# Expert rows of four visits turned by TensorE into PSUM, and the GELU output tiles in a ring of four

## The chip, the cores and the metric

The program runs on one core of a Trainium2 chip. Its engines work side by side and meet through semaphores: PE (TensorE) multiplies, DVE (VectorE) and ACT (ScalarE) do elementwise work and can read PSUM, POOL (GpSimd) does elementwise work in SBUF and issues the indirect DMAs (gathers and scatters by row numbers), SP issues the plain DMAs. The metric is the device time in microseconds of one execution. All times below are microseconds unless they say ns.

## The reference, cut to what matters

```python
x = x + tanh(g_xattn) * attention(layernorm(x), ctx)        # not touched by the change
# mixture of experts, 16 experts (E), D = 256, DFF = 1024, 64 slots for each batch and expert
affinity = sinkhorn(gate_logits / exp(log_temp))            # 6 rounds
gates, idx = top_k(affinity, 64)
expert_in = take_along_axis(layernorm(x), idx)              # (b, e, 64, D), b = 16
h = gelu(einsum('becd,edf->becf', expert_in, w1) + b1)      # tanh form of gelu
expert_out = einsum('becf,efd->becd', h, w2) + b2
out.at[b, idx].add(gates * expert_out)
x = x + tanh(g_ffn) * out
```

Every expert thus takes 16 x 64 = 1024 rows, in two halves of 512. The change touches only the last third of the program, in which the experts' work is done.

## The kernel before, in words

The span has two parts. Up to about 420 us the attention, the routing and some early expert work run; from 420 us on the function `experts` runs. Its work is a list of 248 steps, `ORDER`, and the number of a step in it is called its position q. A step is (expert e, half h, block m): 128 of the 1024 hidden units, for 512 rows. Half 1 of every expert, and both halves of the experts 4 to 15, are full steps; half 0 of the experts 0 to 3 (`RAW = 4`) already had its first product taken in the part before 420 us, kept in the tiles `stash`, so its steps lack the first product. Positions 0 to 55 are the mixed part: after four full steps, full steps (even q) and stash steps (odd q) take turns up to position 51, and the steps 52 to 55 are full. From position 56 on all steps are full. Each engine walks the list in the order of its code:

- PE at position q: `hidden_step(q)`, if the step is full, six matmuls of 512 columns into one of two banks `hidden_ps`; then `out_step(q - 2)`, twelve matmuls of 256 columns, which add the second product of the step two positions back into four banks (two named `first_bank`, two `out_ps`). `out_step(q)` waits until `h_lo` of q is there.
- ACT at position q: GELU from `hidden_ps` or from the stash into the tile `hidden`, then `h_hi`, the copy rounded to fp32r. Behind these come, where tables say so: `round_x` (the rounded copy `x_hi` of turned rows), `scale_out` (two tiles `o_rows`), and `split_w_hi` (the rounded copy of a weight tile for the next expert).
- DVE at position q: `h_lo` = hidden - h_hi; then, where tables say so, `add_b2` (`o_sum` = the four banks + b2), `split_x_lo` (`x_lo`, the rest of x after rounding), and `turn_blocks`.
- POOL at position q: `fetch_rows` (four gathers, for the visit two later), `split_w_lo` (`w_lo` = w_in - w_hi), `add_rows` (four scatters that add into the output).

A visit is one (expert, half) whose first product is taken in this part. Its gathered rows must be turned, so that D lies along the partitions. Visit 0 was turned before 420 us; before the change all others are turned by DVE, in 16 block transposes (`turn_blocks`) into the SBUF tile `xT`. The table `TURNS` says at which position ACT rounds each of the two halves k of a visit's turned rows (DVE takes `x_lo` one position later); `BLOCKS` places the transposes. `SPLITS` places the weight splits, in the mixed part on the odd positions. `SCALES` takes, for experts below 4, the first positions from the fourth after the end of an expert's half on that neither `SPLITS` nor `TURNS` uses; `ADDS` puts the four scatters of `add_rows` one position behind. So a change of `TURNS` also moves scales and scatters.

The rounding tiles `h_hi` and `h_lo` are in rings of four. The tile `hidden` is one of two, so that ACT, before the GELU of position q, waits for `h_lo` of q - 2:

```python
if q >= 2:
    act.wait_ge(h_done, q - 1)
```

## Time and profile before

| | us |
|---|---|
| median of 3 runs | 1125.41 (1124.38 to 1126.08) |
| the profiled execution, its own time | 1123.89 |
| its span, first to last instruction | 1122.1 |
| PE busy | 1067.2 (95%) |
| DVE busy | 791.1 (71%) |
| ACT busy | 705.7 (63%) |
| POOL busy | 681.0 (61%) |

The span is the profiler's, and some 1.8 us of the execution's own time lie around it. Matmuls overlap in the records, so a busy PE only says that PE always had a matmul in it. Idle time of an engine matters only where the engine that sets the end waits for it.

### The profile page before, as it was taken

How to read it: one execution, taken by the hardware profiler on the slowest of the kernel's cores; microseconds unless marked ns; L12 is line 12 of the kernel's file. 1: busy time of each engine (PE TensorE's matmuls, PEld its weight loads, DVE VectorE, ACT ScalarE, POOL GpSimd, SP SyncE). 2: the span in 40 equal slices, each digit the busy share in tenths (PEclk: the TensorE clock that was granted, in tenths of full speed). 3: DMA queues.
4: the chain of work that ended last, by engine and by line, in shares of the span. 5: the costliest groups of instructions: out<-in, count | busy, mean ns of one | idle time of the engine just before them, and what ended most of it. 6: DMA issues, size and time to landing. Idle time of an engine off the chain costs nothing.

```text
span 1122.1 us, 23991 instructions
## 1 busy us (share of the span) xinstructions
PE 1067.2 (95%) x9008; PEld 927.0 (83%) x9008; DVE 791.1 (71%) x1481; ACT 705.7 (63%) x1303; POOL 681.0 (61%) x665
## 2 busy tenths in 40 slices
PE   8999999999989878988999999999999999999996
PEld 7778788877777667887889989898898988998995
DVE  5556656578655658777788778877888778887852
ACT  3565666666524656776766666666666676666663
POOL 3234444433354854766867676777677777777654
PEclk9999999999989999999999999999999999999999
DMA  3122222212353322444535444444444444444333
GB/s 94 33 81 83 82 79 81 77 49 63 97 148 100 112 76 85 99 82 104 99 88 108 94 98 99 96 93 95 108 91 90 95 104 95 90 98 99 85 39 38
DMA packets 110322, 98.93 MB, mean 88 GB/s; under 512 B 12800, under 2 KB 104064, under 8 KB 110208
## 3 DMA queue, kind: packets, MB, share of 16 engines
q1 hardware_dynamic: 85632, 63.82, 19.2%
q0 software_dynamic: 24576, 33.57, 18.2%
q8 instruction: 73, 1.20, 0.4%
q14 instruction: 41, 0.34, 0.1%
HBM read 71.92 MB, written 25.43 MB: 87 GB/s over the span
## 4 chain that ended last, share of the span: by engine, by line
PE 34%; POOL 11%; issue 10%; DVE 4%; ACT 3%; POOLq 0%; ACTq 0%; DVEq 0%
PE ex_hidden_ps L1811 16%; PE first_bank L1819 9%; PE out_ps L1819 8%; POOL out_x L1687 5%; POOL x_rows L1676 3%; DVE h_lo L1782 3%; POOL w_lo L1668 3%; ACT hidden L1728 1%; DVE xT L1765 1%; ACT o_rows L1719 1%; ACT h_hi L1736 1%; ACT w_hi L1708 0%; DVE ex_x_lo L1753 0%; DVE o_sum L1775 0%; POOLq L1608 0%
## 5 line engine op out<-in xcount | busy, mean ns | idle before, releaser
L1782 DVE TENSOR_TENSOR h_lo<-hidden,h_hi 128x512 fp32r<-128x512 f32 x248 | 241.6, 976 | 146.0 <-ACT h_hi L1736 141.8
L1728 ACT ACTIVATE hidden<-ex_hidden_ps,consts 128x512 f32<-128x512 f32 x224 | 154.1, 688 | 193.3 <-PE ex_hidden_ps L1811 169.9
L1687 POOL DMA_INDIRECT out_x<-o_rows,slot_row x128 | 219.0, 1711 | 52.3 <-issue 33.3
L1668 POOL TENSOR_TENSOR w_lo<-w_in,w_hi 128x512 fp32r<-128x512 f32 x120 | 164.2, 1417 | 120.0 <-ACT w_hi L1708 117.6
L1765 DVE STREAM_TRANSPOSE xT<-x_rows 32x256 f32<-32x256 f32 x432 | 188.4, 436 | 15.1
L1811 PE MATMUL ex_hidden_ps<-ex_x_hi,w_hi 128*128 128x512 f32 x448 | 178.6, 399 | 2.6 <-POOL w_lo L1668 1.4
L1811 PE MATMUL ex_hidden_ps<-ex_x_lo,w_hi 128*128 128x512 f32 x448 | 177.4, 396 | 0.0
L1811 PE MATMUL ex_hidden_ps<-ex_x_hi,w_lo 128*128 128x512 f32 x448 | 174.7, 390 | 0.0
L1736 ACT ACTIVATE h_hi<-hidden 128x512 fp32r<-128x512 f32 x248 | 157.0, 633 | 23.1 <-ACT hidden L1728 0.8
L1819 PE MATMUL out_ps<-w_hi,h_hi 128*128 128x256 f32 x512 | 145.9, 285 | 15.4 <-DVE h_lo L1782 15.4
L1819 PE MATMUL out_ps<-w_hi,h_lo 128*128 128x256 f32 x512 | 145.5, 284 | 0.0
L1819 PE MATMUL out_ps<-w_lo,h_hi 128*128 128x256 f32 x512 | 145.3, 284 | 0.0
L1819 PE MATMUL first_bank<-w_hi,h_hi 128*128 128x256 f32 x480 | 136.3, 284 | 0.5 <-DVE h_lo L1782 0.4
L1819 PE MATMUL first_bank<-w_hi,h_lo 128*128 128x256 f32 x480 | 136.2, 284 | 0.0
L1819 PE MATMUL first_bank<-w_lo,h_hi 128*128 128x256 f32 x480 | 136.1, 284 | 0.0
L1676 POOL DMA_INDIRECT x_rows<-x_scratch,slot_row x104 | 114.0, 1096 | 34.7 <-issue 30.9
L1226 DVE TENSOR_REDUCE neg_max<-first_bank 128x4 f32<-128x480 f32 x128 | 77.7, 649 | 70.7 <-PE first_bank L866 70.7
L1819 PEld LDWEIGHTS out_ps<-w_hi,h_hi 128*128 128x128 f32 x512 | 98.1, 192 | 24.3 <-DVE h_lo L1782 19.2
L663 ACT ACTIVATE probT<-score_ps 120x512 f32<-120x512 f32 x128 | 69.5, 595 | 54.1 <-PE score_ps L882 54.1
L1819 PEld LDWEIGHTS out_ps<-w_lo,h_hi 128*128 128x128 f32 x512 | 98.3, 192 | 4.5
L1811 PEld LDWEIGHTS ex_hidden_ps<-ex_x_hi,w_lo 128*128 128x128 f32 x448 | 84.5, 189 | 19.4
L1819 PEld LDWEIGHTS out_ps<-w_hi,h_lo 128*128 128x128 f32 x512 | 98.3, 192 | 0.0
(215 smaller groups left out, 2333.7 us busy)
## 6 DMA issues: line engine op xcount, KB each, us to landing
w_in<-in_w SPq DMA_DIRECT2D x272, 128.0 KB, 2.3
recip_rows<-slot_index_scratch SPq DMA_DIRECT2D x64, 128.0 KB, 2.7
x_in<-in_x SPq DMA_DIRECT2D x16, 256.0 KB, 2.8
x_scratch<-x SPq DMA_DIRECT2D x32, 128.0 KB, 1.7
out_x<-x_out SPq DMA_DIRECT2D x16, 256.0 KB, 2.4
x_rows<-x_scratch,slot_row POOLq DMA_INDIRECT x128, 2.8
recip_rows<-in_w SPq DMA_DIRECT2D x16, 128.0 KB, 2.3
b<-in_b SPq DMA_DIRECT2D x16, 128.0 KB, 3.2
```

The costliest lines, as they stand in the source:

```text
L663: act.activation(probT[h][:, j, :], score_ps[i][0:KC, :], ACT.Exp, scale=SCALE).then_inc(exp_done, 1)
L1226: dve.tensor_reduce(neg_max[t][:, j, :], max_ps[i][:, 0:G * KC].rearrange("p (g k) -> p g k", k=KC), AX, ALU.max, negate=True).then_inc(ma ...
L1668: pool.tensor_tensor(w_lo[e % 2][:, m, :], w_in[m % W_RING][:, :], w_hi[e % 2][:, m, :].bitcast(F32), ALU.subtract).then_inc(w_done, 1)
L1676: pool.indirect_dma_start(out=x_rows[n % 2][t][:, :], out_offset=None, in_=keep["x2_rows"], in_offset=bass.IndirectOffsetOnAxis(ap=slot_ro ...
L1687: pool.indirect_dma_start(out=dram["out"], out_offset=bass.IndirectOffsetOnAxis(ap=slot_row[:, e, TS * h + t:TS * h + t + 1], axis=0), in_ ...
L1719: act.activation(o_rows[h][t][:, :], o_sum[h][:, t * D:t * D + D], ACT.Copy, scale=consts[:, e, M + TS * h + t:M + TS * h + t + 1]).then_i ...
L1728: act.activation(hidden[q % 2][:, :], hidden_ps[f % 2][:, :], ACT.Gelu_apprx_tanh, bias=consts[:, e, m:m + 1]).then_inc(gelu_done, 1)
L1736: act.activation(h_hi[q % 4][:, :], hidden[q % 2][:, :], ACT.Copy).then_inc(h_hi_done, 1)
L1765: dve.transpose(dst[j, :, :, i], src[i, :, :, j]).then_inc(x_turned, 1)
L1782: dve.tensor_tensor(h_lo[q % 4][:, :], hidden[q % 2][:, :], h_hi[q % 4][:, :].bitcast(F32), ALU.subtract).then_inc(h_done, 1)
L1811: ins = pe.matmul(hidden_ps[f % 2][:, :], w[e % 2][:, m, d * P:d * P + P], x[n % 2][:, d, :], start=(i == 0), stop=(i == 3 * KD - 1))
L1819: ins = pe.matmul(out_ps[h][t // 2][:, (t % 2) * D:(t % 2) * D + D], x[q % 4][:, t * P:t * P + P], w[e % 2][:, m, D:2 * D], start=(m == 0 ...
```

## The change

Three things change. For the visits 1 to 4 (`BY_TENSOR = 4`) PE turns the rows: eight groups of four transposes of 128x128 against the identity, into two PSUM banks `xT_ps` that were free. PE issues a group behind `hidden_step(q)` and `out_step(q - 2)` of the position at which ACT rounds it; ACT and DVE read the bank instead of `xT`, and ACT waits for the group. The rounding of these visits moves to the visit's second and fourth step. And `hidden` gets two more buffers, in the dead tile `stash[0]`, so that ACT waits for `h_lo` of q - 4 instead of q - 2. Visits 5 to 27 are still turned by DVE.

```diff
+BY_TENSOR = RAW
...
         for k in range(KD):
-            rounds[at[first_round + k]] = (n + 1, k)
+            rounds[at[2 * k + 1 if n + 1 <= BY_TENSOR else 3 + k]] = (n + 1, k)
...
+        if n + 1 > BY_TENSOR:
...
+        hidden = sb2("hidden", [P, HS]) + [stash[0][:, r, :] for r in range(2)]
...
+        xT_ps = [bank(f"ex_xT_ps{k}") for k in range(KD)]
...
+        def turned(n, k):
+            if n <= BY_TENSOR:
+                return x_turned, KD * (n - 1) + k + 1
+            return blocks_turned, 4 * 4 * (n - BY_TENSOR)
+
+        def turned_rows(n, k):
+            return xT_ps[k][:, :] if n <= BY_TENSOR else xT[:, k, :]
...
             def round_x(n, k):
-                act.wait_ge(x_turned, 4 * 4 * n)
-                act.activation(x_hi[n % 2][:, k, :], xT[:, k, :], ACT.Copy).then_inc(x_hi_done, 1)
+                act.wait_ge(*turned(n, k))
+                act.activation(x_hi[n % 2][:, k, :], turned_rows(n, k), ACT.Copy).then_inc(x_hi_done, 1)
...
-                if q >= 2:
-                    act.wait_ge(h_done, q - 1)
+                if q >= 4:
+                    act.wait_ge(h_done, q - 3)
...
+            def turn_rows(n, k):
+                if k == 0:
+                    pe.wait_ge(rows_in[n % 2], 64 * (n // 2 + 1))
+                if n >= 2:
+                    pe.wait_ge(x_done, KD * (n - 2) + k + 1)
+                for t in range(TS):
+                    ins = pe.transpose(xT_ps[k][:, t * P:t * P + P], x_rows[n % 2][t][:, k * P:k * P + P], ident[:, :])
+                ins.then_inc(x_turned, 1)
...
                 if 2 <= q < len(ORDER) - HELD + 2:
                     out_step(q - 2)
+                if q in TURNS and TURNS[q][0] <= BY_TENSOR:
+                    turn_rows(*TURNS[q])
```

The order on the engines moves at three places. The groups of PE stand at the positions 1 and 3, 14 and 18, 30 and 34, 46 and 50.

DVE, from the first `h_lo` (position 0). Before:

```order
L1782 TENSOR_TENSOR h_lo0_7521<-hidden0_7515,h_hi0_7517 128x512
L1765 STREAM_TRANSPOSE xT_7525<-x_rows1_65 32x4x2x32 x4
L1782 TENSOR_TENSOR h_lo1_7522<-hidden1_7516,h_hi1_7518 128x512
L1775 TENSOR_TENSOR o_sum0_7528<-first_bank0,b20_7526 128x512
L1775 TENSOR_TENSOR o_sum0_7528<-first_bank1,b20_7526 128x512
L1765 STREAM_TRANSPOSE xT_7525<-x_rows1_65 32x4x2x32 x4
L1782 TENSOR_TENSOR h_lo2_7523<-hidden0_7515,h_hi2_7519 128x512
L1765 STREAM_TRANSPOSE xT_7525<-x_rows1_65 32x4x2x32 x4
```

And now, at the same place:

```order
L1786 TENSOR_TENSOR h_lo0_7521<-hidden0_7515,h_hi0_7517 128x512
L1786 TENSOR_TENSOR h_lo1_7522<-hidden1_7516,h_hi1_7518 128x512
L1779 TENSOR_TENSOR o_sum0_7528<-first_bank0,b20_7526 128x512
L1779 TENSOR_TENSOR o_sum0_7528<-first_bank1,b20_7526 128x512
L1786 TENSOR_TENSOR h_lo2_7523<-stash0_60,h_hi2_7519 128x512
L1758 TENSOR_TENSOR ex_x_lo1_69<-ex_xT_ps0,ex_x_hi1_67 128x512
```

The four transposes behind each `h_lo` are gone, `h_lo` of position 1 follows that of position 0 directly, and position 2 reads the third GELU buffer.

POOL, from position 28, with expert 2 in the mixed part: the gathers, the splits `w_lo` for expert 3, and the scatters `out_x` of expert 1, half 1. Before:

```order
L1676 DMA x_rows0_64<-x1_scratch,slot_row_53 128x256 x4
L1668 TENSOR_TENSOR w_lo1_71<-w_in0_56,w_hi1_70 128x512
L1668 TENSOR_TENSOR w_lo1_71<-w_in1_57,w_hi1_70 128x512
L1668 TENSOR_TENSOR w_lo1_71<-w_in2_58,w_hi1_70 128x512
L1687 DMA out_x<-o_rows10_7534,slot_row_53 4096x256
L1687 DMA out_x<-o_rows11_7535,slot_row_53 4096x256
L1687 DMA out_x<-o_rows12_7536,slot_row_53 4096x256
L1687 DMA out_x<-o_rows13_7537,slot_row_53 4096x256
L1668 TENSOR_TENSOR w_lo1_71<-w_in3_59,w_hi1_70 128x512
L1668 TENSOR_TENSOR w_lo1_71<-w_in0_56,w_hi1_70 128x512
L1668 TENSOR_TENSOR w_lo1_71<-w_in1_57,w_hi1_70 128x512
```

And now:

```order
L1681 DMA x_rows0_64<-x1_scratch,slot_row_53 128x256 x4
L1673 TENSOR_TENSOR w_lo1_71<-w_in0_56,w_hi1_70 128x512
L1673 TENSOR_TENSOR w_lo1_71<-w_in1_57,w_hi1_70 128x512
L1673 TENSOR_TENSOR w_lo1_71<-w_in2_58,w_hi1_70 128x512
L1673 TENSOR_TENSOR w_lo1_71<-w_in3_59,w_hi1_70 128x512
L1673 TENSOR_TENSOR w_lo1_71<-w_in0_56,w_hi1_70 128x512
L1692 DMA out_x<-o_rows10_7534,slot_row_53 4096x256
L1692 DMA out_x<-o_rows11_7535,slot_row_53 4096x256
L1692 DMA out_x<-o_rows12_7536,slot_row_53 4096x256
L1692 DMA out_x<-o_rows13_7537,slot_row_53 4096x256
L1673 TENSOR_TENSOR w_lo1_71<-w_in1_57,w_hi1_70 128x512
```

The scatters moved from position 34 to position 37, behind two more splits. The same happens at expert 3 (from 50 to 53) and at expert 1 (from 18 to 21); the very first scatters moved from 11 to 7, and those at 27 and 43 stay.

## Rows read from the trace of the kernel before

**Rows 1.** Stretches: busy time of PE, PEld, DVE, ACT, POOL; granted clock; DMA share, GB/s.

```profile
420.36:562.31 141.95, 127.95 (x840) 116.34 (x841) 106.68 (x140) 101.00 (x174) 94.14 (x69) 0.98 0.43 94
...
600.00:1100.00 500.00, 498.57 (x3170) 451.46 (x3169) 388.18 (x600) 337.03 (x569) 360.09 (x255) 1.00 0.44 91
```

**Rows 2.** Who waited for whom, 420 to 562: total, times, longest.

```profile
ACT hidden L1728 <- DVE h_lo L1782: 15.7, 6, 3.7
...
PE out_ps L1819 <- DVE h_lo L1782: 13.1, 7, 3.0
...
PE first_bank L1819 <- DVE h_lo L1782: 0.4, 1, 0.4
```

**Rows 3.** Timeline of PE: start, duration, and in brackets the idle time before.

```profile
430.54 0.39 PE L1819 MATMUL out_ps<-w_hi,h_hi 128*128 128x256 f32 x1 [3.02 <-DVE h_lo L1782]
...
483.58 0.39 PE L1819 MATMUL out_ps<-w_hi,h_hi 128*128 128x256 f32 x1 [2.86 <-DVE h_lo L1782]
...
511.16 0.39 PE L1819 MATMUL out_ps<-w_hi,h_hi 128*128 128x256 f32 x1 [1.48 <-DVE h_lo L1782]
```

**Rows 4.** Chain of waits: start, duration, what; groups that ran freely, and one after a wait.

```profile
447.50 1.39 PE ex_hidden_ps L1811 x6
448.89 1.43 PE out_ps L1819 x12
...
483.58 1.69 PE out_ps L1819 x12
```

**Rows 5.** Timeline of DVE: start, duration.

```profile
425.88 4.61 DVE L1782 TENSOR_TENSOR h_lo<-hidden,h_hi 128x512 fp32r<-128x512 f32 x1
...
478.01 5.52 DVE L1782 TENSOR_TENSOR h_lo<-hidden,h_hi 128x512 fp32r<-128x512 f32 x1 [0.29 <-ACT h_hi L1736]
...
506.96 4.74 DVE L1782 TENSOR_TENSOR h_lo<-hidden,h_hi 128x512 fp32r<-128x512 f32 x2 [1.43 <-ACT h_hi L1736]
```

**Rows 6.** Timeline of POOL: start, duration of what is merged in a row.

```profile
426.19 3.73 POOL L1668 TENSOR_TENSOR w_lo<-w_in,w_hi 128x512 fp32r<-128x512 f32 x3
...
478.66 4.31 POOL L1668 TENSOR_TENSOR w_lo<-w_in,w_hi 128x512 fp32r<-128x512 f32 x3
...
506.77 3.77 POOL L1668 TENSOR_TENSOR w_lo<-w_in,w_hi 128x512 fp32r<-128x512 f32 x3
510.71 1.89 POOL L1687 DMA_INDIRECT out_x<-o_rows,slot_row  x1 [0.17 <-issue]
```

**Rows 7.** One source line each, whole span: durations min/median/max in ns, first and last start.

```profile
L1782 DVE TENSOR_TENSOR h_lo<-hidden,h_hi x248: 678/693/5524, 423.4 to 1107.8; 128x512 fp32r<-128x512 f32 x124
L1765 DVE STREAM_TRANSPOSE xT<-x_rows x432: 425/436/443, 424.0 to 1074.3; 32x256 f32<-32x256 f32 x144
L1775 DVE TENSOR_TENSOR o_sum<-first_bank,b x32: 672/681/684, 430.4 to 1095.7; 128x512 f32<-128x512 f32 x32
L1753 DVE TENSOR_TENSOR ex_x_lo<-xT,ex_x_hi x54: 677/686/3993, 441.4 to 1081.0; 128x512 fp32r<-128x512 f32 x54
L1401 DVE TENSOR_TENSOR ex_x_lo<-score_ps,ex_x_hi x10: 690/692/692, 331.9 to 417.4; 128x512 fp32r<-128x512 f32 x10
```

**Rows 8.** Timeline of PE: one group of four transposes, earlier in the program.

```profile
416.07 0.66 PE L935 MATMUL score_ps<-ident,x_rows 128*128 128x128 f32 x4
416.48 0.36 PE L1093 MATMUL first_bank<-w_hi,w_hi 128*128 128x256 f32 x1
```

**Rows 9.** Timeline of ACT, at positions 1, 35 and 36.

```profile
424.50 0.63 ACT L1736 ACTIVATE h_hi<-hidden 128x512 fp32r<-128x512 f32 x1
...
508.69 0.62 ACT L1708 ACTIVATE w_hi<-w_in 128x512 fp32r<-128x512 f32 x1
511.14 0.69 ACT L1728 ACTIVATE hidden<-ex_hidden_ps,consts 128x512 f32<-128x512 f32 x1 [1.83 <-DVE h_lo L1782]
```

**Rows 10.** Two stretches of 4 us, columns as in the first group.

```profile
431.00:435.00 4.00, 4.00 (x17) 3.48 (x16) 3.78 (x9) 1.36 (x3) 1.27 (x1) 0.57 0.45 131
414.00:418.00 4.00, 4.00 (x32) 3.81 (x33) 1.99 (x3) 2.44 (x4) 2.71 (x3) 1.00 0.33 98
```

More of the change, by code:

```diff
@@ L1557, in turn_positions @@
         at = [AT[e, h, m] for m in range(M)]
-        if n == 0:
-            shares, first_round = ((at[0], 4), (at[1], 4), (at[2], 4), (at[3], 4)), 4
-        else:
-            before = [AT[(*VISITS[n - 1], m)] for m in range(M)]
-            shares = ((before[5], 2 if n > 1 else 0), (before[6], 3), (before[7], 3), (at[0], 3 if n > 1 else 4),
-                      (at[1], 3), (at[2], 2 if n > 1 else 3))
-            first_round = 3
-        for k in range(KD):
-            rounds[at[first_round + k]] = (n + 1, k)
-        done = 0
-        for q, share in shares:
-            blocks[q] = (n + 1, range(done, done + share))
-            done += share
+        for k in range(KD):
+            rounds[at[2 * k + 1 if n + 1 <= BY_TENSOR else 3 + k]] = (n + 1, k)
+        if n + 1 > BY_TENSOR:
+            before, done = [AT[(*VISITS[n - 1], m)] for m in range(M)], 0
+            for q, share in ((before[5], 2), (before[6], 3), (before[7], 3), (at[0], 3), (at[1], 3), (at[2], 2)):
+                blocks[q] = (n + 1, range(done, done + share))
+                done += share
     return rounds, blocks
@@ L1635, in experts @@
         w_hi_done, w_done = sem("w_hi_done"), sem("w_done")
-        x_turned, x_hi_done, x_done = sem("x_turned"), sem("x_hi_done"), sem("x_done")
+        x_turned, blocks_turned, x_hi_done, x_done = (sem(n) for n in ("x_turned", "blocks_turned", "x_hi_done", "x_done"))
         hidden_done, gelu_done = sem("hidden_done"), sem("gelu_done")
@@ L1673, in fetch_rows @@
                 if n >= 3:
-                    pool.wait_ge(x_turned, 4 * 4 * (n - 2))
+                    pool.wait_ge(*turned(n - 2, KD - 1))
                 for t in range(TS):
@@ L1727, in _ @@
                     act.wait_ge(hidden_done, f + 1)
-                    act.activation(hidden[q % 2][:, :], hidden_ps[f % 2][:, :], ACT.Gelu_apprx_tanh,
+                    act.activation(hidden[q % 4][:, :], hidden_ps[f % 2][:, :], ACT.Gelu_apprx_tanh,
                                    bias=consts[:, e, m:m + 1]).then_inc(gelu_done, 1)
                 else:
-                    act.activation(hidden[q % 2][:, :], stash[e][:, m, :], ACT.Gelu_apprx_tanh,
+                    act.activation(hidden[q % 4][:, :], stash[e][:, m, :], ACT.Gelu_apprx_tanh,
                                    bias=consts[:, e, m:m + 1]).then_inc(gelu_done, 1)
@@ L1735, in _ @@
                 act.wait_ge(gelu_done, q + 1)
-                act.activation(h_hi[q % 4][:, :], hidden[q % 2][:, :], ACT.Copy).then_inc(h_hi_done, 1)
+                act.activation(h_hi[q % 4][:, :], hidden[q % 4][:, :], ACT.Copy).then_inc(h_hi_done, 1)
                 if q in TURNS:
@@ L1752, in split_x_lo @@
                 dve.wait_ge(x_hi_done, KD * (n - 1) + k + 1)
-                dve.tensor_tensor(x_lo[n % 2][:, k, :], xT[:, k, :], x_hi[n % 2][:, k, :].bitcast(F32), ALU.subtract
+                dve.tensor_tensor(x_lo[n % 2][:, k, :], turned_rows(n, k), x_hi[n % 2][:, k, :].bitcast(F32), ALU.subtract
                                   ).then_inc(x_done, 1)
@@ L1762, in turn_blocks @@
                         dve.wait_ge(rows_in[n % 2], 64 * (n // 2 + 1))
-                        if n >= 2:
-                            dve.wait_ge(x_done, KD * (n - 1))
-                    dve.transpose(dst[j, :, :, i], src[i, :, :, j]).then_inc(x_turned, 1)
+                        dve.wait_ge(x_done, KD * (n - 1))
+                    dve.transpose(dst[j, :, :, i], src[i, :, :, j]).then_inc(blocks_turned, 1)
             def add_b2(e, h):
@@ L1781, in _ @@
                 dve.wait_ge(h_hi_done, q + 1)
-                dve.tensor_tensor(h_lo[q % 4][:, :], hidden[q % 2][:, :], h_hi[q % 4][:, :].bitcast(F32), ALU.subtract
+                dve.tensor_tensor(h_lo[q % 4][:, :], hidden[q % 4][:, :], h_hi[q % 4][:, :].bitcast(F32), ALU.subtract
                                   ).then_inc(h_done, 1)
```

3 lines of the change are left out of this document (1 added, 2 removed).

## The prediction

> **What bounds the kernel now.** I read the windows first. From 600 to 1100 us PE has a matmul in 498.57 of 500 us, at full clock [rows 1]. So in the regular part, from position 56 on, PE is the bound and has nothing to give back; the change adds nothing to it there and takes nothing from it. The mixed part, 420.36 to 562.31, is different: PE is busy for 127.95 of 141.95 us at a granted clock of 0.98 [rows 1]. The change acts there, so its worth is read there.
>
> What would those 141.95 us be without any wait? The chain of waits shows groups that ran freely: six matmuls of a first product in 1.39, twelve of a second product in 1.43 [rows 4]. PE issues 32 of the first kind and 54 of the second before position 56: 32 x 1.39 + 54 x 1.43 = 44.5 + 77.2 = 121.7. That leaves 20.2 us. The waits name 13.5 of them: PE's second products waited for DVE's `h_lo`, eight times, 13.1 + 0.4 [rows 2]. Three of the eight stand in [rows 3]; 2.86 and 1.48 come twice each, an expert apart, and the other three are 1.11, 0.39 and 0.32. A group that starts after such a wait takes 1.69 instead of 1.43 [rows 4]: 8 x 0.26 = 2.1. Twice the granted clock then falls: to a mean of 0.57 over 4 us in 431 to 435, behind the wait of 3.02 [rows 10], and just so in 523 to 527, behind the second of the two of 2.86. Each costs 4 x 0.43 = 1.7 us of full clock, together 3.4. 13.5 + 2.1 + 3.4 = 19.0; the other 1.2 are pieces of 0.1 to 0.4, which I leave.
>
> Why is `h_lo` late? Its median is 0.69 us, its longest 5.52 [rows 7]. The two timelines side by side answer it: the long ones, 4.61 at 425.88, 5.52 at 478.01 and 4.74 (two of them) at 506.96 [rows 5], each lie over a run of three `w_lo` that POOL does back to back, 3.73 to 4.31 us long [rows 6]. These runs form because POOL is first held by eight or by four indirect DMAs, while ACT's `w_hi` goes on and three splits pile up. Not every DVE instruction is held: a transpose never takes over 0.44 us, an `o_sum` (one input from PSUM) never over 0.69, and `x_lo` with its rows in PSUM 0.69 in ten of ten, while the same `x_lo` with both inputs in SBUF goes up to 3.99 [rows 7]. What is held is an operation of DVE with two SBUF inputs while POOL subtracts.
>
> **The change part by part.**
>
> *Transposes on PE.* Eight groups of four. A group earlier in the program starts at 416.07 and the next matmul at 416.48 [rows 8]: 0.41 us of PE. 8 x 0.41 = **3.3 us added**, all on the path. Nothing hides it except that it lets PE arrive later at a wait. The semaphores in front of a group are old by then: the rows were gathered a visit earlier, the bank was emptied 12 or more positions before, and visit 1's rows are gathered before this part begins. Lower bound 0.27 (the group's records less their overlap, if it runs into a wait), upper 0.66 (the whole record) [rows 8]: 2.2 to 5.3 in all.
>
> *Transposes off DVE.* 64 x 0.44 = 28 us less on DVE [rows 7], which is not itself the bound. It pays where a transpose pushes an `h_lo` into a run of `w_lo`. That is the start: `h_lo` of position 1 could run at 425.2, since ACT has its `h_hi` at 424.50 + 0.63 [rows 9], but stands behind four transposes until 425.88, is caught by the run that begins at 426.19, and ends at 430.49 [rows 5, 6]; PE waits 3.02 [rows 3]. Now it starts at 425.2 and is over at 425.9, before the run. `h_lo` of position 2 is caught instead (its `h_hi` is there at about 427.5) and ends at the run's end plus 0.57, about 430.5; PE, with two groups of 0.41 put in, wants it at 431.2. So the 3.02, the 0.32 behind it and the fall of the clock go.
>
> *Scatters moved on POOL.* The scatters at 18, 34 and 50 stood between the run at `fetch_rows` and three more splits; it is these second runs that cost 2.86 each (478.66 and its repetition). Now they stand at 21, 37 and 53, behind two more splits. In the 4 x 1.9 us that four scatters take [rows 6], only two `w_hi` come, one per 4.25 us (1.39 + 2 x 1.43), so the second run shrinks to two or falls apart. An `h_lo` has about 2 us of slack: that of position 34 starts at 506.96 [rows 5], would end at 507.65, and PE wants it at 511.16 - 1.48 = 509.68 [rows 3]. So a run of two (2/3 of 3.77, 2.5 us) costs 0 to 1.1, by where it falls. I count positions 11, 15, 25 and 41 and take 0.6, 0.4, 0.6 and 0.2 = 1.8 (bounds 0 and 3.6).
>
> The other side: at 34 and 50 nothing breaks the run at `fetch_rows` any more. Before, POOL did three `w_lo` from 506.77 and then the scatters at 510.71 [rows 6], and PE waited 1.48 [rows 3]. Reckoned on the old clock, for 34: the group at position 30 makes PE's side 0.41 later than POOL's, so the third `w_lo` ends at 510.54 - 0.41 = 510.1. ACT's `w_hi` of position 35 was done at 509.31 [rows 9]; its `x_hi` now waits for the turning behind `out_step(32)`, 0.45 later, so 509.8. The fourth split thus follows at once, and the run ends at 511.4, `h_lo` at 511.95. PE wants it at 509.68 + 0.41 = 510.1: a wait of 1.9. If DVE gets in before the fourth, 510.7 and 0.6. I take 1.2 for each of the two (bounds 0.4 and 1.9).
>
> Here a rule would give another sum. By the rows, DVE was let in only when all three splits were over. The Trainium skill (SBUF — State Buffer, "Who interferes with whom") says that the engine that issues first holds the shared port pair for one whole instruction and that a `tensor_tensor` with both inputs in SBUF contends with GpSimd's reads. That agrees on which operations are held; but if the pair were handed over after each instruction, an `h_lo` would be late by one `w_lo` at most, and the waits at 34 and 50 would be gone: 2.4 us more gain. The rows say otherwise, so the sum goes by them.
>
> *ACT's new wait.* Eight times ACT waits for a group of PE. Behind `x_hi` stand the next GELU, `h_hi` and `w_hi`. ACT has room (101 of 141.95 busy, [rows 1]), and PE's own need of these is 2 us off: cost 0, up to 0.45 each if that room is gone.
>
> *The ring of four.* ACT waited 15.7 us for `h_lo` in the mixed part, six times [rows 2]. But each of these waits ends together with PE's own (511.14 for ACT [rows 9], 511.16 for PE [rows 3]): PE waits for the very `h_lo` that is held, and a deeper ring does not free it. It only lets ACT have the next ones ready. Gain 0 (up to 0.6 us in small waits at 562 to 565). In the regular part it finds nothing to do.
>
> **The sum.** Waits left: 0 + 1.8 + 2.4 = 4.2, against 13.5: 9.3 gained. Groups after a wait: 6 x 0.26 = 1.6 against 2.1: 0.5. Clock: no wait as long as 2.86 is expected, but half a fall may remain, 0.8 against 3.4: 2.6. Transposes: -3.3. Together **9.1 us faster**. The profiled execution's own 1123.89 becomes 1114.8; it lies 1.5 below the median of the runs, so the median goes from 1125.41 to **1116.3**. With the bounds of this case: waits left 0.8 to 7.4, clock 0 to 3.4: 14 to 3.5 us faster, **1111.0 to 1121.9**. That a difference within 0.2% (2.3 us) can't be told from no change holds for all that follows.
>
> **The rivals.**
>
> *The runs of `w_lo` stay as costly.* Only the start is won (3.3 of waits and one fall of the clock, 1.7), the eight groups take 3.3 of it back, and the four-long runs at 34 and 50 cost as much as the second runs did. Gain 1.7, about 1123.7, between 1121.9 and 1126. For it: run lengths depend on where DMAs end, to half a microsecond. Against: PE's slack is enough for runs of two. Chance 0.14.
>
> *The clock falls behind the transposes (the other side).* At each of the eight groups PE does 0.41 us of another kind of work. If the granted clock fell behind each as it fell at 431, 1.7 us a time, 8 x 1.7 = 13.6 would be lost: 9.1 - 13.6, so 4.5 slower, 1129.9. It decides from six of the eight on. Against it: two groups lie in 414 to 418, and the granted clock is 1.00 throughout [rows 10]. The Trainium skill (TensorE: Matmul & The Clock Gate, "Part 4: PE-mode transpose") says that transposes don't count as PE work for the full clock the way matmuls do, which speaks for this rival; these rows don't bear it out for groups of four between matmuls. Chance 0.05.
>
> *Runs of four spread into the regular part.* ACT no longer waits for `h_lo` there, `w_hi` comes earlier, and runs that DVE now gets into close up. One wait of 1.2 for each of some twelve experts would cost 14 us and give 1131. Against: PE paces ACT there, and the 498.57 of 500 busy show no wait near. Chance 0.04.
>
> *The transposes were all that mattered:* no run costs anything any more, 14 to 16 us faster, 1109.5 to 1111. Chance 0.07.
>
> **How the numbers follow.** My forecast has 0.70, the rivals 0.14, 0.05, 0.04 and 0.07. Faster by over 0.2%: 0.70 + 0.07 + a good third of 0.14 = 0.83. Within 0.2%: 0.08. Slower: 0.09. The range takes the forecast's own and the faster half of the first rival: 1111.0 to 1122.8.
>
> **What the changed profile would show.** In the mixed part: PE's waits for `h_lo` at about 4 us instead of 13.5; none near 427 to 431, where `h_lo` of position 1 takes 0.7; none of 2.86; runs of four `w_lo` after the gatherings at 28 and 44 with an `h_lo` of over 5 us under each; eight groups of 0.41; `x_lo` of the visits 1 to 4 never over 0.7. The clock near 1.00 throughout. The time from the first expert matmul to position 56 falls from 142 to 133, and all of the gain lies there. I am wrong if the second runs are still three long, if PE's waits move to new positions with the same sum, or if the regular part changes its length.

## The result, and the profile after

| | before | after |
|---|---|---|
| median of 4 runs each | 1125.74 (1124.38 to 1127.05) | 1118.36 (1117.12 to 1119.48) |
| the profiled execution, its own time | 1123.89 | 1117.12 |
| its span | 1122.1 | 1115.3 |
| mixed part | 141.95 | 136.06 |
| from position 56 to the end | 559.79 | 559.56 |

The ratio is 0.9932 with a 95% interval of 0.9917 to 0.9947: 7.7 us faster by the ratio (6.0 to 9.3), 7.4 by the medians. The forecast was 9.1 faster, 1116.3; the time lies inside the range. By the two profiled executions 6.8 us are gone, of which the mixed part gave 5.9. The 0.7 us ahead of the mixed part are no part of the change: the code there is the same, and over the profiles shown below the start of the mixed part lies anywhere between 417.5 and 422.7.

The page of the changed kernel, its first part (busy time of each engine, share of the span, instructions):

```profile
PE 1064.5 (95%) x9040; PEld 925.1 (83%) x9040; DVE 758.5 (68%) x1417; ACT 706.0 (63%) x1303; POOL 679.9 (61%) x665
```

DVE is busy for 32.6 us less than before (28 of them the transposes), ACT and POOL as long as they were. The windows, in the columns of [rows 1], the first from the first expert matmul to position 56:

```profile
419.68:555.74 136.06, 127.73 (x872) 117.33 (x873) 72.09 (x82) 101.08 (x173) 90.44 (x67) 1.00 0.44 97
600.00:1090.00 490.00, 488.46 (x3106) 442.49 (x3107) 383.36 (x597) 328.75 (x555) 353.70 (x251) 1.00 0.44 92
```

PE is now busy for 127.7 of 136.1 us there, at a granted clock of 1.00 where [rows 1] have 0.98; the regular part is as full as it was. The waits from 418 to 562 (total, times, longest):

```profile
PE first_bank L1832 <- DVE h_lo L1786: 7.1, 5, 1.7
ACT ex_x_hi L1717 <- PE ex_xT_ps L1810: 4.1, 7, 1.6
PE out_ps L1832 <- DVE o_sum L1779: 1.0, 1, 1.0
PE out_ps L1832 <- DVE h_lo L1786: 0.2, 1, 0.2
```

So PE waits 8.25 us for DVE, seven times, against 13.5 in eight. ACT's new wait is 4.1 us long in all and leaves no trace on PE. The seven, from the timeline of PE:

```profile
432.31 0.39 PE L1832 MATMUL out_ps<-w_hi,h_hi 128*128 128x256 f32 x1 [0.20 <-DVE h_lo L1786]
...
453.40 0.36 PE L1832 MATMUL out_ps<-w_hi,h_hi 128*128 128x256 f32 x1 [0.97 <-DVE o_sum L1779]
...
460.40 0.38 PE L1832 MATMUL first_bank<-w_hi,h_hi 128*128 128x256 f32 x1 [0.66 <-DVE h_lo L1786]
...
484.31 0.39 PE L1832 MATMUL first_bank<-w_hi,h_hi 128*128 128x256 f32 x1 [1.69 <-DVE h_lo L1786]
...
503.99 0.39 PE L1832 MATMUL first_bank<-w_hi,h_hi 128*128 128x256 f32 x1 [1.51 <-DVE h_lo L1786]
...
523.23 0.38 PE L1832 MATMUL first_bank<-w_hi,h_hi 128*128 128x256 f32 x1 [1.69 <-DVE h_lo L1786]
...
542.92 0.39 PE L1832 MATMUL first_bank<-w_hi,h_hi 128*128 128x256 f32 x1 [1.53 <-DVE h_lo L1786]
```

The second products that wait are those of the positions 3, 12, 15, 25, 33, 41 and 49. Against [rows 3], the 3.02 at position 1 and both 2.86 are gone and 0.20 stand at position 3, but four waits of 1.5 to 1.7 stand at new positions. What holds them is seen in the timelines of DVE and of POOL:

```profile
424.48 0.69 DVE L1786 TENSOR_TENSOR h_lo<-hidden,h_hi 128x512 fp32r<-128x512 f32 x1 [1.07 <-ACT h_hi L1741]
...
426.73 3.63 DVE L1786 TENSOR_TENSOR h_lo<-stash,h_hi 128x512 fp32r<-128x512 f32 x1 [0.36 <-ACT h_hi L1741]
...
449.71 2.34 DVE L1786 TENSOR_TENSOR h_lo<-hidden,h_hi 128x512 fp32r<-128x512 f32 x1 [2.23 <-ACT h_hi L1741]
451.98 1.27 DVE L1779 TENSOR_TENSOR o_sum<-out_ps,b 128x512 f32<-128x512 f32 x2
...
480.61 3.64 DVE L1786 TENSOR_TENSOR h_lo<-hidden,h_hi 128x512 fp32r<-128x512 f32 x1 [1.45 <-ACT h_hi L1741]
...
500.03 3.90 DVE L1786 TENSOR_TENSOR h_lo<-hidden,h_hi 128x512 fp32r<-128x512 f32 x1 [1.45 <-ACT h_hi L1741]
```

```profile
426.00 3.80 POOL L1673 TENSOR_TENSOR w_lo<-w_in,w_hi 128x512 fp32r<-128x512 f32 x3
...
448.36 3.14 POOL L1673 TENSOR_TENSOR w_lo<-w_in,w_hi 128x512 fp32r<-128x512 f32 x2
...
480.61 3.09 POOL L1673 TENSOR_TENSOR w_lo<-w_in,w_hi 128x512 fp32r<-128x512 f32 x2
...
499.61 3.77 POOL L1673 TENSOR_TENSOR w_lo<-w_in,w_hi 128x512 fp32r<-128x512 f32 x3
505.04 1.29 POOL L1673 TENSOR_TENSOR w_lo<-w_in,w_hi 128x512 fp32r<-128x512 f32 x1 [1.66 <-ACT w_hi L1713]
```

Every long `h_lo` still lies over a run of `w_lo` and ends 0.55 to 0.56 after it. The first two are now 0.69 and free; that of position 2 is caught instead, as predicted, and ends at 430.36, just as PE comes to it at 430.41. The one behind it, of position 3, is the one that PE waits 0.20 for. The run at 499.61 is three long, not four: the fourth `w_lo` comes 1.66 us later, when ACT has its `w_hi`. And the runs of two, at 480.61 and 39 us later, cost 1.69 each. Last, two pieces of the chain of waits from 480 to 500:

```profile
484.31 1.70 PE first_bank L1832 x12
...
493.09 0.44 PE ex_xT_ps L1810 x4
```

A group of four transposes takes 0.44 of PE's time; a second product after a wait 1.70, as before [rows 4].

These rows are all of the mixed part. From position 56 on, DVE is not always kept out to the end of a run. Of POOL, of DVE, and the third `w_lo` of that run by itself:

```profile
640.09 4.27 POOL L1673 TENSOR_TENSOR w_lo<-w_in,w_hi 128x512 fp32r<-128x512 f32 x3
641.37 1.83 DVE L1786 TENSOR_TENSOR h_lo<-hidden,h_hi 128x512 fp32r<-128x512 f32 x1 [1.53 <-ACT h_hi L1741]
642.73 1.62 POOL L1673 TENSOR_TENSOR w_lo<-w_in,w_hi 128x512 fp32r<-128x512 f32 x1
```

The `h_lo` ends at 643.20, 0.55 behind the second `w_lo` (which ends at 642.65), and it is the third `w_lo` that takes longer, 1.62 instead of 1.29. The difference lies in the records of POOL: here the third begins 0.09 after the second has ended, while in the runs of the mixed part each begins at least 0.05 before the end of the one ahead of it. The changed kernel has 16 such places behind position 56, with gaps of 0.08 to 0.11, and DVE got in at each; at its 14 places from the first expert matmul on where the records overlap by 0.05 or more while DVE stands waiting, it got in at none. Over all fourteen kernels DVE was let in at 229 places with no overlap over 0.02 and at six with 0.04 to 0.08; it was kept out at 164, all of them with an overlap of 0.03 or more.

### The profile page after: what moved, and what is told of

Its sections match the earlier page's. It is cut to its first block, busy times and chain, and to the rows that moved or that the text cites. A ratio compares the mean times of both kernels' runs of the same rounds, so it can differ in the third digit from the quotient of the medians.

```text
span 1115.3 us, 23989 instructions
## 1 busy us (share of the span) xinstructions
PE 1064.5 (95%) x9040; PEld 925.1 (83%) x9040; DVE 758.5 (68%) x1417; ACT 706.0 (63%) x1303; POOL 679.9 (61%) x665
## 4 chain that ended last, share of the span: by engine, by line
PE 34%; POOL 11%; issue 10%; ACT 4%; DVE 3%; POOLq 0%; ACTq 0%
PE ex_hidden_ps L1824 16%; PE first_bank L1832 10%; PE out_ps L1832 8%; POOL out_x L1692 5%; POOL x_rows L1681 3%; POOL w_lo L1673 3%; DVE h_lo L1786 2%; ACT hidden L1733 1%; ACT o_rows L1724 1%; ACT h_hi L1741 1%; ACT w_hi L1713 1%; ACT hidden L1736 0%; PE ex_xT_ps L1810 0%; POOLq L1603 0%; DVE o_sum L1779 0%
## 5 line engine op out<-in xcount | busy, mean ns | idle before, releaser
L1786 DVE TENSOR_TENSOR h_lo<-hidden,h_hi 128x512 fp32r<-128x512 f32 x124 | 128.3, 1034 | 132.6 <-ACT h_hi L1741 131.1
L1769 DVE STREAM_TRANSPOSE xT<-x_rows 32x256 f32<-32x256 f32 x368 | 160.5, 436 | 13.1
L1733 ACT ACTIVATE hidden<-ex_hidden_ps,consts 128x512 f32<-128x512 f32 x112 | 77.1, 688 | 100.4 <-PE ex_hidden_ps L1824 99.7
L1786 DVE TENSOR_TENSOR h_lo<-stash,h_hi 128x512 fp32r<-128x512 f32 x124 | 108.5, 876 | 45.5 <-ACT h_hi L1741 43.2
L1733 ACT ACTIVATE stash<-ex_hidden_ps,consts 128x512 f32<-128x512 f32 x112 | 77.1, 688 | 84.5 <-PE ex_hidden_ps L1824 78.8
L1832 PEld LDWEIGHTS first_bank<-w_hi,h_hi 128*128 128x128 f32 x480 | 91.6, 191 | 13.2 <-DVE h_lo L1786 8.6
```

The source lines that it names most:

```text
L1733: act.activation(hidden[q % 4][:, :], hidden_ps[f % 2][:, :], ACT.Gelu_apprx_tanh, bias=consts[:, e, m:m + 1]).then_inc(gelu_done, 1)
L1769: dve.transpose(dst[j, :, :, i], src[i, :, :, j]).then_inc(blocks_turned, 1)
L1786: dve.tensor_tensor(h_lo[q % 4][:, :], hidden[q % 4][:, :], h_hi[q % 4][:, :].bitcast(F32), ALU.subtract).then_inc(h_done, 1)
L1832: ins = pe.matmul(out_ps[h][t // 2][:, (t % 2) * D:(t % 2) * D + D], x[q % 4][:, t * P:t * P + P], w[e % 2][:, m, D:2 * D], start=(m == 0 ...
```

## The experiments

After the result I held this theory: all that is left of PE's waits comes from runs of `w_lo` that pile up behind the indirect DMAs, and the change gains by two things, DVE's lighter load and the new places of the scatters. The rivals: DVE's load alone is the cause, and the runs and the scatters' places don't matter (A); the ring of four gave the gain (B); PE's transposes cost more than their 3.5 us, so that the change would be better without them (C).

The table has what all kernels measured. Ratios are to the kernel before on the same chip; "mixed", the waits of PE for DVE in it (their number), the granted clock and "rest" (from position 56 on) come from one profile of each, in us.

| kernel | ratio [95%] | mixed | waits | clock | rest |
|---|---|---|---|---|---|
| before | 1 | 141.95 | 13.5 (8) | 0.98 | 559.8 |
| after | 0.9932 [0.9917, 0.9947] | 136.06 | 8.25 (7) | 1.00 | 559.6 |
| ring only | 1.0000 [0.9981, 1.0018] | 143.29 | 13.75 (8) | 0.96 | 560.0 |
| turning, ring of two | 0.9936 [0.9913, 0.9959] | 134.47 | 6.7 (5) | 1.00 | 559.6 |
| after, scatters back | 0.9926 [0.9899, 0.9952] | 133.51 | 6.45 (6) | 1.00 | 559.4 |
| before, scatters moved | 1.0033 [1.0019, 1.0048] | 146.24 | 16.5 (11) | 0.96 | 559.9 |
| after, DVE's load given back | 1.0037 [1.0023, 1.0051] | 145.61 | 12.6 (7) | 0.96 | 560.4 |
| after, groups of PE twice | 0.9937 [0.9921, 0.9954] | 137.26 | 6.3 (6) | 1.00 | 559.7 |
| after, spread | 0.9859 [0.9826, 0.9892] | 127.40 | 0.9 (2) | 1.00 | 557.4 |
| before, spread | 0.9876 [0.9858, 0.9894] | 133.03 | 6.7 (7) | 0.99 | 555.7 |
| after, regular order | 0.9943 [0.9918, 0.9967] | 136.06 | 8.2 (7) | 1.00 | 557.3 |
| after, spread in the mixed part only | 0.9864 [0.9829, 0.9898] | 127.43 | 0.9 (2) | 1.00 | 559.3 |
| spread, scatters back | 0.9830 [0.9797, 0.9863] | 126.81 | 0.5 (2) | 1.00 | 556.1 |
| spread, scatters back, ring of two | 0.9821 [0.9795, 0.9847] | 126.82 | 0.5 (2) | 1.00 | 555.4 |

### The parts of the change, one at a time

The ring alone, on the kernel before:

```diff
-        hidden = sb2("hidden", [P, HS])
+        hidden = sb2("hidden", [P, HS]) + [stash[0][:, r, :] for r in range(2)]
-                if q >= 2:
-                    act.wait_ge(h_done, q - 1)
+                if q >= 4:
+                    act.wait_ge(h_done, q - 3)
```

> The kernel before with the ring of four alone; DVE still turns all rows. Theory 1 (PE's waits are set by where POOL's runs of w_lo fall on an h_lo; the ring does not free a held h_lo): waits of PE for h_lo in the mixed part stay at 12 to 15 us, time within 2 us of 1125.7. Rival 'the ring gave the gain': at least 5 us faster, under 1121, PE's waits under 9 us.

The ratio is 1.0000: no gain. In the profile the first wait of PE is 4.21 instead of 3.02 and both 2.86 are 2.63, and 1.11 is 0.60, which leaves about the same sum, 13.75. So rival B falls: freeing ACT doesn't free the `h_lo` that is held. The longer first wait is the ring's own doing: ACT, no longer held at position 3, has a fourth `w_hi` ready, POOL's first run is four long, 4.96 us at 426.52 instead of 3.73, and the `h_lo` under it takes 5.81 instead of 4.61. The other way round, the changed kernel with the old ring of two (the same edit reversed):

> The changed kernel with the ring of two; PE turns the rows of the visits 1 to 4, scatters at their new places. Theory 1: about the changed kernel's 1118.4, between 1116.5 and 1120.5, since ACT's waits for h_lo end together with PE's own. Rival 'the ring gave the gain': 1123 or more.

0.9936, which the ratio can't tell from the whole change; its profile has 1.6 us less of mixed part. Both profiles thus put the ring slightly on the costly side, 1.3 and 1.6 us, but no ratio shows it. I read it as zero.

The first wait of this kernel is not the ring's doing: 2.03 at position 1, where the changed kernel has 0.20 at position 3. The kernel below that issues PE's groups twice has the same, 1.62. Its first rows of DVE and of POOL (first expert matmul at 418.54, in the changed kernel at 419.68):

```profile
423.35 4.83 DVE L1786 TENSOR_TENSOR h_lo<-hidden,h_hi 128x512 fp32r<-128x512 f32 x1 [0.99 <-ACT h_hi L1741]
```

```profile
423.85 3.76 POOL L1673 TENSOR_TENSOR w_lo<-w_in,w_hi 128x512 fp32r<-128x512 f32 x3
```

The `h_lo` of position 1 starts 4.8 us after the first expert matmul, as in the changed kernel, but POOL's run starts after 5.3 us instead of 6.3, since the last two of the four gathers ahead of it took 0.95 each instead of 1.45 and 1.46. So the `h_lo` is caught. Of the nine kernels here in which PE turns and DVE has no idle transposes, this happened in two. What decides it lies within hundredths of a microsecond: the third gather and the `h_lo` of position 0 start within 0.07 of each other, and either the gather takes 1.45 and the `h_lo` 0.69, or the gather 0.95 and the `h_lo` 0.77. So a difference of up to 1.8 us between two mixed parts can be this alone.

Now the scatters. The changed kernel with the scales and scatters of the early experts at their old places, though `TURNS` has moved:

```diff
-    taken, scales, adds = set(SPLITS) | set(TURNS), {}, {}
+    old = {4, 6, 18, 20, 34, 36, 50, 52} | {q for q in TURNS if q > 56}
+    taken, scales, adds = set(SPLITS) | old, {}, {}
```

> The changed kernel with scales and scatters at the places they had before (scatters at 11, 18, 34 and 50). Theory 1: the second runs of three w_lo behind the scatters come back and hold an h_lo twice for over 5 us, so the two waits of 2.9 return: 2 to 5 us slower than the changed kernel, 1120.5 to 1123.5. Rival 'only DVE's load counted' (the transposes pushed every h_lo back, POOL's order is of no account): 1118.4 within 1.

This was a miss. I expected it to be slower by the second runs that come back, and it isn't: 0.9926, and a mixed part 2.5 us shorter than that of the whole change. The runs did come back, as the timelines of POOL and DVE of this kernel show:

```profile
473.06 4.33 POOL L1674 TENSOR_TENSOR w_lo<-w_in,w_hi 128x512 fp32r<-128x512 f32 x3
...
510.10 4.32 POOL L1674 TENSOR_TENSOR w_lo<-w_in,w_hi 128x512 fp32r<-128x512 f32 x3
```

```profile
473.50 4.45 DVE L1787 TENSOR_TENSOR h_lo<-stash,h_hi 128x512 fp32r<-128x512 f32 x1 [0.65 <-ACT h_hi L1742]
...
509.52 6.05 DVE L1787 TENSOR_TENSOR h_lo<-stash,h_hi 128x512 fp32r<-128x512 f32 x2 [1.50 <-ACT h_hi L1742]
```

The run at 473.06 costs 1.70 and the one at 510.10 costs 2.79; but the other positions cost 1.30, 0.24 and twice 0.21, and the sum is 6.45 against 8.25. So moving the scatters does take the second runs away, but what takes their place costs more by these two profiles (in both the `h_lo` of position 1 is free). Their places alone, on the kernel before:

```diff
-    taken, scales, adds = set(SPLITS) | set(TURNS), {}, {}
+    new = {1, 3, 14, 18, 30, 34, 46, 50} | {q for q in TURNS if q > 56}
+    taken, scales, adds = set(SPLITS) | new, {}, {}
```

> The kernel before with nothing but scales and scatters moved to their new places (7, 21, 37, 53). Theory 1: the waits of 2.86 and the second fall of the clock go, others of 1 to 2 us come: 1 to 5 us faster, 1121 to 1124.7. Rival 'only DVE's load counted': no change, 1125.7 within 1.

A second miss, and one that the ratio shows: 1.0033, interval clear of 1. The waits go from 13.5 to 16.5, eleven of them, and the clock falls three times instead of twice. So the half of my theory that gave the scatters' move a gain falls: the move costs, 4.3 us of mixed part here, and 2.5 in the changed kernel by its profile alone (those two ratios overlap).

### What the transposes are worth, on either engine

The changed kernel, in which DVE does as many transposes as before at the old places, but of a constant tile into the unused `xT`; the output of it is not touched by them:

```diff
+IDLE_TURNS = {0: 4, 1: 4, 2: 4, 3: 4, 8: 3, 10: 3, 12: 4, 14: 3, 16: 3, 22: 2, 24: 3, 26: 3, 28: 3, 30: 3, 32: 2,
+              38: 2, 40: 3, 42: 3, 44: 3, 46: 3, 48: 2}
...
+                for ij in range(IDLE_TURNS.get(q, 0)):
...
+                    dve.transpose(dst[j, :, :, i], src[i, :, :, :]).then_inc(idle_turned, 1)
```

> The changed kernel, and DVE also does as many transposes as before, of a constant tile into xT where nobody reads them, at the old places. It gives DVE its load back without anything else. If the load on DVE is what the change took away: waits of PE back to 14 to 18 us, as in the kernel before with moved scatters, and the gain is gone, ratio 1.0 to 1.005 (the eight groups on PE are paid on top). If not the load but the earlier rounding or the x_lo from PSUM gave the gain: ratio 0.993.

The whole gain is gone: 1.0037, a mixed part of 145.61, 9.6 us more than without them. Where they went is in the waits, 12.6 against 8.25, and in the windows (columns as in [rows 1], the clock third from the end):

```profile
440.00:460.00 20.00, 18.16 (x125) 16.73 (x124) 14.56 (x20) 13.20 (x23) 13.32 (x10) 0.97 0.43 81
460.00:480.00 20.00, 20.00 (x136) 18.62 (x135) 10.89 (x21) 14.38 (x25) 8.00 (x7) 0.94 0.31 86
480.00:500.00 20.00, 18.04 (x116) 16.64 (x115) 13.29 (x19) 13.73 (x25) 15.77 (x11) 0.91 0.51 87
500.00:520.00 20.00, 17.90 (x115) 16.53 (x115) 14.30 (x19) 12.73 (x22) 12.02 (x10) 0.91 0.40 92
```

20 x (0.03 + 0.06 + 0.09 + 0.09) = 5.4 us of full clock; with the 4.3 us of waits that is 9.7. So the load taken off DVE is worth some 9.6 us here, although DVE is busy for only 72 of 136 us. The pair of kernels with moved scatters, DVE turning and PE turning, says nearly the same, 10.2: 146.24 against 136.06. And since the earlier rounding and the `x_lo` from PSUM are still in the kernel with the idle transposes, they are not what gave the gain.

The other side, PE's groups. Each issued twice:

```diff
-                for t in range(TS):
+                for t in (*range(TS), *range(TS)):
```

> The changed kernel with each of PE's eight groups of four transposes issued twice (the second writes the same values again). It prices the term '8 x 0.41 = 3.3 us, all on the path': 3 to 4 us slower than the changed kernel if it holds; under 1.5 if the waits behind the groups hide it.

3.5 us more work on PE, but the mixed part is only 1.2 longer, and the ratio, 0.9937, can't be told from 0.9932. The waits say why: the second products of the positions 33 and 49 stand right behind a group, and their waits fall from 1.51 and 1.53 to 0.19 each. What PE does ahead of a wait comes out of the wait. This kernel also has the first wait of 1.62 where the changed kernel has 0.20, so of the 1.2 us nothing need be the transposes'. ACT waits 9.0 us for the groups instead of 4.1, and nothing on PE waits for ACT. Rival C falls.

### The runs of `w_lo`

If the runs are what is left, they must go when POOL's DMAs no longer come in blocks of four or eight. In this kernel POOL holds gathers and scatters in a list, and behind each `w_lo` of the mixed part it issues two of them:

```diff
+            due = []
...
-                    fetch_rows(VISIT_NO[e, h] + 2)
-                if q in SPLITS:
+                    due += [(fetch_rows, (VISIT_NO[e, h] + 2, t)) for t in range(TS)]
+                if 0 < q < SPREAD and q in SPLITS:
...
-                    add_rows(*ADDS[q])
+                    due += [(add_rows, (*ADDS[q], t)) for t in range(TS)]
+                if q in SPLITS or not 0 < q < SPREAD:
+                    for _ in range(2 if 0 < q < SPREAD else len(due)):
+                        if due:
+                            issue, what = due.pop(0)
+                            issue(*what)
+                if not 0 < q < SPREAD and q in SPLITS:
+                    split_w_lo(*SPLITS[q])
```

`SPREAD` is 56. The edit has a side effect: from position 56 on, a scatter now stands ahead of the `w_lo` of its position instead of behind it. More on that below.

> The changed kernel, and POOL issues its gathers and scatters in the mixed part two at a time behind each w_lo instead of four or eight in a row; same work. Theory 1 (runs of w_lo behind several DMAs hold an h_lo): no run of three is left after the first one, PE's waits fall from 8.2 to under 3 us, 4 to 7 us faster than the changed kernel (ratio to the kernel before about 0.988). Rival 'DVE's load' or any cause other than the runs: as the changed kernel, ratio 0.993.

0.9859, 15.8 us faster than before by the ratio. The timelines of POOL and DVE:

```profile
470.46 1.62 POOL L1695 DMA_INDIRECT out_x<-o_rows,slot_row  x1
472.38 1.65 POOL L1695 DMA_INDIRECT out_x<-o_rows,slot_row  x1 [0.30 <-issue]
473.51 1.84 POOL L1674 TENSOR_TENSOR w_lo<-w_in,w_hi 128x512 fp32r<-128x512 f32 x1
475.52 1.83 POOL L1695 DMA_INDIRECT out_x<-o_rows,slot_row  x1 [0.17 <-ACT o_rows L1735]
477.65 1.67 POOL L1695 DMA_INDIRECT out_x<-o_rows,slot_row  x1 [0.30 <-issue]
478.78 1.87 POOL L1674 TENSOR_TENSOR w_lo<-w_in,w_hi 128x512 fp32r<-128x512 f32 x1
```

```profile
477.21 0.69 DVE L1797 TENSOR_TENSOR h_lo<-hidden,h_hi 128x512 fp32r<-128x512 f32 x1 [1.29 <-ACT h_hi L1752]
479.33 1.87 DVE L1797 TENSOR_TENSOR h_lo<-stash,h_hi 128x512 fp32r<-128x512 f32 x1 [1.43 <-ACT h_hi L1752]
```

Each `w_lo` stands alone (in the whole mixed part of this kernel only the first run, behind the gathers of position 0, is left). An `h_lo` can still meet one, as at 479.33, but then it is held by one instruction, takes 1.87 us, and is in time. The waits are 0.9 us in place of 8.25. The edit on the kernel before, where DVE still turns:

> The kernel before with the same spread DMAs on POOL, all rows turned by DVE. Theory 1: most of the 13.5 us of waits but for the start go, 5 to 10 us faster than before (ratio 0.991 to 0.996): the runs, not the transposes, make the waits of the later positions. Rival 'DVE's load': waits of 10 us or more stay, within 3 us of before.

0.9876. Here the waits are 6.7, of which 2.99 is the one at the start: the four gathers of position 0 were not spread, and `h_lo` of position 1 stands behind four transposes as before. So both causes are real and rival A falls in its pure form: turning alone (with the scatters at their old places) shortens the mixed part by 8.4 us, spreading alone by 8.9, both together by 15.1 (the last row of the table), 2.2 less than their sum. I read the overlap as one wait with two causes: a transpose delays an `h_lo` into a run and the run then holds it. (The kernel with turning alone has the ring of four as well, the one with the spread alone doesn't; by the runs above that is worth nothing.)

### The regular part, and the best version

The spread kernels gained 2 to 4 us behind position 56 too, which I had not meant. Two kernels tell it from the spread. The first has only the new order from position 56 on, the second only the spread ahead of it:

```diff
-                if q in SPLITS:
+                if q < 56 and q in SPLITS:
                     split_w_lo(*SPLITS[q])
                 if q in ADDS:
                     add_rows(*ADDS[q])
+                if q >= 56 and q in SPLITS:
+                    split_w_lo(*SPLITS[q])
```

> The changed kernel, with one thing else: from position 56 on, where POOL has both a scatter group and a w_lo at one position, the scatters go first, as they also did in the two kernels with spread DMAs; the mixed part as in the changed kernel. If that order removes the eight small waits of PE for w_lo in the regular part (0.18 each, and 0.27 for the group behind): 2 to 4 us faster than the changed kernel, all behind position 56. If those kernels gained only in the mixed part: as the changed kernel.

> The changed kernel with the gathers and scatters spread in the mixed part alone, and POOL's old order from position 56 on. The runs theory: 7 to 9 us off the mixed part (136.1 to about 128), nothing behind it, ratio to the kernel before 0.985 to 0.988. If the clean gain of the spread kernel came mostly from its order in the regular part: ratio 0.990 or more.

The spread in the mixed part alone keeps all of its gain there (127.43) and leaves the rest at 559.3; the order alone leaves the mixed part at 136.06 and shortens the rest to 557.3. The waits of the whole span, first the changed kernel, then the one with the new order:

```profile
PE ex_hidden_ps L1824 <- POOL w_lo L1673: 1.5, 8, 0.2
```

```profile
PE ex_hidden_ps L1826 <- POOL w_lo L1673: 1.4, 1, 1.4
```

Eight waits of 0.2, mostly 45.6 us apart, so one with each of eight experts, become a single one of 1.4, early in the regular part:

```profile
663.99 0.50 PE L1824 MATMUL ex_hidden_ps<-ex_x_hi,w_hi 128*128 128x512 f32 x1 [0.18 <-POOL w_lo L1673]
```

```profile
576.82 0.50 PE L1826 MATMUL ex_hidden_ps<-ex_x_hi,w_hi 128*128 128x512 f32 x1 [1.39 <-POOL w_lo L1673]
```

The first row is one of the eight in the changed kernel, the second is the one of the other kernel. The new wait eats up what the waits themselves gained; most of the 2.2 us is in the groups that no longer start behind a wait. Each such wait costs 0.45, its own 0.18 and 0.27 for the slower group behind it: the 45.56 us from 715.35 on in the changed kernel, with one of them, are 45.12 in the other. Eight are 3.6, the new wait costs 1.7. The ratios, 0.9943 and 0.9932, don't tell the two kernels apart. But all five kernels of the table with the new order have a rest of 555.4 to 557.4, three of them without the new wait, and all nine with the old one 559.3 to 560.4.

Then everything that had shown no cost: spread, scatters at their old places, with the ring of four and with the ring of two.

> The spread kernel with scales and scatters at the places of the kernel before. With no runs left the place of the scatters should be of no account: within 1.5 us of the spread kernel's mixed part (127.4) and the same ratio, 0.984 to 0.988. If the place matters in itself: 2 us or more apart.

> The same again with the ring of two, so of the change only the turning on TensorE is left, plus the spread. If the ring is inert: as the kernel with the ring of four beside it, within 1.5 us. If the ring is needed once the runs are gone: 2 to 5 us slower.

0.9830 and 0.9821, with mixed parts of 126.81 and 126.82: the ring is worth nothing once more, and the scatters' places, which cost 2.5 us in the changed kernel, cost 0.6 when the DMAs are spread (127.40 against 126.81). The windows of the last kernel, over its mixed part:

```profile
421.25:548.07 126.82, 126.33 (x872) 117.17 (x873) 66.85 (x82) 100.61 (x173) 95.60 (x69) 1.00 0.49 106
```

PE has a matmul in it for 126.33 of 126.82 us. Groups that never wait would need 121.7 and the eight groups of transposes 3.5, together 125.2; 1.6 us are left. This version, turning by PE with spread DMAs and nothing else of the change, beats both kernels: 1104.79 against 1123.91 for the kernel before on the same chip.

## Why the prediction came out as it did

The forecast was in range for reasons that held in part. By its own steps:

- **What bounds the kernel** held. All of the gain is in the mixed part; the rest differs by 0.2 us. The ideal of 121.7 was borne out within 1.6 us by the kernels almost without waits (126.8 = 121.7 + 3.5 + 1.6).
- **The transposes on PE** were put at 3.3 (8 x 0.41) and took 3.5 (8 x 0.44). As a term of the sum it was right; as a price of the work it was too high. Doubling them added 1.2, because some stand ahead of a wait.
- **The transposes off DVE.** The start went as written: `h_lo` of position 1 takes 0.69, that of position 2 is held until 430.36, PE waits only 0.20, at position 3, and there is no fall of the clock. That was in part luck: in two of the nine kernels with PE turning the `h_lo` of position 1 was caught and cost 1.6 and 2.0, a case that I had not counted. And I had put the worth of this step at the start alone. Giving the load back costs 9.6 us all over the mixed part, more than the 5.9 that the whole change gained there.
- **Scatters moved on POOL** is the step that failed. It gave the four positions behind them 1.8 us of waits; the two runs of two cost 1.69 each, position 15 costs 0.66, and 0.97 stand at position 12, where `add_b2` is queued behind a held `h_lo`, 5.0 in all. Two sizes were off. I put the run of two at 2.5 us and it is 3.1 (480.61), and I took 2 us of slack from position 34, where at position 25 it is 1.3: without the run `h_lo` would end at 480.61 + 0.69 = 481.30, and PE wants it at 484.31 - 1.69 = 482.62. With those, 3.64 - 0.69 - 1.32 = 1.6. And the sign of the whole step was wrong: the moved scatters cost 4.3 us with DVE turning and 2.5 with PE turning.
- **The runs at 34 and 50**, 1.2 each, came out at 1.51 and 1.53, near enough, but not by what I had written: the runs are three long, not four, and catch the `h_lo` of 33 and 49 (3.90), so they begin earlier against PE than on the old clock. That the price of these two was nearly right is luck.
- **Clock.** I kept half a fall, 0.8; there was none, so 3.4 came back instead of 2.6. The rival that it falls behind the transposes is refuted by eight groups of four and, in the kernel that issues them twice, eight of eight, all at 1.00. In the kernel with idle transposes on DVE, which has the groups too, the clock does fall three times, to 0.57 or 0.58 over 4 us, but beside waits of PE that end at 458.35, 492.99 and 512.91, none behind a group. With this the statement of the Trainium skill (TensorE: Matmul & The Clock Gate, "Part 4: PE-mode transpose") that transposes don't count as PE work shows no effect in these traces, where four or eight stand between matmuls.
- **The ring of four** and **ACT's new wait** at 0: held. That the ring only lets ACT have the next ones ready was right too, but this is not free: alone it made the first run four long.

Together: waits +5.3 for a forecast of +9.3, groups after waits +0.3 for +0.5, clock +3.4 for +2.6, transposes -3.5 for -3.3, and 0.4 of small pieces that I had not counted: 5.9 for 9.1. The mixed part is 136.06 where I forecast 133. The step that failed is "Waits left: 0 + 1.8 + 2.4 = 4.2", in whose place 8.25 stand: 0.20, 5.0 and 3.0. Of what I had named as a sign of being wrong the profile showed a half: PE's waits moved to new positions, though with a smaller sum.

On the hand-over of the port (the Trainium skill, SBUF — State Buffer, "Who interferes with whom"): if DVE were let in after one instruction, an `h_lo` under a run of three would be late by one `w_lo`. In the mixed part it is held over the whole run in every case shown (3.63, 3.64, 3.90, 4.45), and by one `w_lo` only when that stands alone (1.87). So for the waits of this change the rows decided rightly against the 2.4 us that the handover would have given. But as a rule for all runs my reading was too wide: at the 16 places behind position 56 where the next `w_lo` began only after the last had ended, DVE was let in after one instruction, as that rule would have it.

**What stays open.** Why the clock falls after some waits and not after others. In the kernel with the moved scatters the mean clock over 4 us is low after three waits, of 2.99, 2.15 and 2.14, and full after two of 2.10. The first two of the three, and the first of the two:

```profile
431.00:435.00 4.00, 4.00 (x18) 3.73 (x19) 3.79 (x8) 1.58 (x3) 1.28 (x1) 0.63 0.44 140
492.00:496.00 4.00, 4.00 (x18) 3.63 (x17) 2.18 (x5) 1.49 (x3) 2.19 (x2) 0.58 0.24 72
513.00:517.00 4.00, 4.00 (x30) 3.74 (x30) 2.68 (x3) 2.59 (x5) 1.28 (x1) 1.00 0.41 124
```

With idle transposes on DVE it falls beside waits of 1.84 and 1.86 and stays full after one of 2.03. And with the scatters back, PE waits 2.79 at 515.03 and the clock stays at 1.00 in that profile. So the length of the wait alone doesn't decide; with one profile of each kernel I can't say what does. Not tried either: spreading the four gathers at position 0, behind which the first run forms.

## What to carry to other kernels

When an engine both issues indirect DMAs and computes something that others wait for, put the DMAs one or two at a time between its computations: a block of four or eight piles the computations up behind it, and here that pile held DVE's subtractions for 3.6 to 5.8 us. Taking the piles apart gained 8.9 us of the mixed part, about as much as taking the transposes off DVE. When a change of one table moves another (here the scatters that avoid `TURNS`), undo the side effect in a run of its own before crediting the change with it. And price an offload by giving the load back as idle work: busy time said that DVE had room for it, and it cost 9.6 us.
